# Expert rows fetched into the room of spent weights, eight slots in the expert loop, six of sixteen sums on TensorE

**Profile.** The page is one execution under the profiler, slowest core; times in us unless marked ns, Lnnn a source line. Parts: engine busy times, 40 slices in busy tenths (PEclk is TensorE's granted clock), DMA queues, the critical chain, the costliest instruction groups (busy, mean ns, idle before and its releaser), DMA issues.

```text
span 603.7 us, 13208 instructions
## 1 busy us (share of the span) xinstructions
PE 471.4 (78%) x3188; PEld 227.6 (38%) x3189; DVE 477.5 (79%) x1294; ACT 270.0 (45%) x626; POOL 240.7 (40%) x334
## 2 busy tenths in 40 slices
PE   0658778888887888888338999999999999999400
PEld 0112223223222222331213666666666656666300
DVE  4767889989999989954464788887888778887488
ACT  2117777767777767765103333333333333333100
POOL 7522235665666664454450323333333233333300
PEclk9999999979999979995559999999999999999955
DMA  3297455665656665564622222222222222221099
GB/s 106 61 295 227 143 184 182 188 195 163 193 188 189 183 190 172 182 214 134 223 104 66 92 86 85 83 83 69 89 86 76 79 89 81 90 90 44 16 353 328
DMA packets 84460, 86.05 MB, mean 143 GB/s; under 512 B 11178, under 2 KB 74689, under 8 KB 84417
## 3 DMA queue, kind: packets, MB, share of 16 engines
q1 hardware_dynamic: 76464, 67.95, 38.0%
q0 software_dynamic: 6864, 17.32, 7.9%
q10 hardware_dynamic: 1088, 0.26, 0.2%
HBM read 46.68 MB, written 27.93 MB: 124 GB/s over the span
## 4 chain that ended last, share of the span: by engine, by line
PE 52%; DVE 25%; DMA 7%; issue 5%; SPq 5%; ACT 3%; POOL 3%; ACTq 1%; DVEq 0%; POOLq 0%
PE bank L998 21%; DVE mx L706 11%; PE bank L1017 10%; PE bank L875 7%; PE bank L885 6%; DVE xs L847 4%; SPq L299 3%; PE bank L1008 3%; PE bank L1027 3%; DVE work L756 3%; ACT work L553 1%; DMA area<-in_ctx 1%; DMA yd<-work,idxc 1%; DMA work<-att_raw 1%; PE bank L966 1%
## 5 line engine op out<-in xcount | busy, mean ns | idle before, releaser
L706 DVE TENSOR_REDUCE mx<-bank 128x2 f32<-128x512 f32 x256 | 170.8, 678 | 15.2 <-PE bank L892 13.6
L553 ACT ACTIVATE work<-bank 128x512 f32<-128x512 f32 x256 | 150.5, 602 | 70.5 <-PE bank L885 66.5
L998 PE MATMUL bank<-wgu,work 128*128 x316 | 149.1, 594 | 2.3 <-ACT work L620 1.5
L528 POOL DMA_INDIRECT yd<-work,idxc x79 | 77.7, 984 | 177.5 <-DVE work L830 173.9
L885 PE MATMUL bank<-area 64*128 64x256 bf16 x512 | 102.9, 289 | 34.8 <-DVE mx L706 24.8
L892 PE MATMUL bank<-area 62*128 62x256 bf16 x512 | 108.1, 299 | 24.9 <-DMA area<-work 15.7
L875 PE MATMUL bank<-work 128*32 128x256 f32 x1024 | 89.1, 423 | 0.1
L1017 PE MATMUL bank<-wdn,work 128*128 x316 | 81.6, 381 | 2.0 <-ACT work L632 2.0
L885 PEld LDWEIGHTS bank<-area 64*128 64x128 bf16 x512 | 30.9, 96 | 123.5 <-ACT work L553 87.1
L620 ACT COPY work<-bank 128x256 f32<-128x256 f32 x79 | 29.4, 372 | 100.4 <-PE bank L1008 100.4
L820 DVE TENSOR_TENSOR work<-bank,area 128x512 f32<-128x512 f32 x79 | 54.7, 692 | 21.3 <-PE bank L998 18.2
(11 more groups left out here) (137 smaller groups left out, 517.2 us busy)
## 6 DMA issues: line engine op xcount, KB each, us to landing
area<-work SPq DMA_DIRECT2D x192, 64.0 KB
work<-xd SPq DMA_DIRECT2D x79, 136.0 KB, 2.1
wgu<-in_L_ffn_gate_up_proj SPq DMA_DIRECT2D x16, 512.0 KB, 4.1
area<-yd SPq DMA_DIRECT2D x16, 512.0 KB, 8.2
wdn<-in_L_ffn_down_proj SPq DMA_DIRECT2D x16, 256.0 KB, 4.6
att_raw<-area SPq DMA_DIRECT2D x16, 256.0 KB, 4.5
work<-att_raw SPq DMA_DIRECT2D x64, 64.0 KB
area<-_L_ffn_gate_up_proj_bias SPq DMA_DIRECT2D x8, 512.0 KB, 6.9
```

The source lines that it names most:

```text
L528: nc.gpsimd.indirect_dma_start(out=yd, out_offset=IndexOnAxis(idxc[:, slot:slot + 1], 0), in_=ysb[:, slot], in_offset=None, bounds_check=T ...
L553: nc.scalar.activation(prob[:, n % HEADS], ST[n % 2][:], ACT.Exp, scale=SCALE).then_inc(S["exp_ready"], 1)
L706: nc.vector.tensor_reduce(mx[:, t % 2, to:to + 2], S1[at % 2][:].rearrange("p (c l) -> p c l", c=2), AX.X, ALU.max).then_inc(S["max_ready" ...
L998: ins = nc.tensor.matmul(GU[slot % 2][:], xT[:, slot % 2, c * P:(c + 1) * P], wgu[:, e, c], start=(c == 0), stop=(c == HC - 1))
```

**Timings so far.**

- time, median of 3 runs: 606.87 us (603.3 to 613.63)
- the profiled execution: 605.57 us, its span 603.7 us
- busy, whole span: PE 471.4 us (78%), DVE 477.5 us (79%), ACT 270.0 us, POOL 240.7 us
- expert stage, first product to last scatter issued (timeline, chain): 320.8 to 568.95 us
- read-back `area<-yd`: 16 transfers of 512 KB
- output: 16 transfers of 128 KB

**Computes.**

```python
x = x + jnp.tanh(g_xattn[0]) * xattn(layernorm(x), ctx_2048, ctx_2048, gamma)   # 32 x 64 x 256, 8 heads
x = x + jnp.tanh(g_ffn[0]) * ffn(layernorm(x), ...)

# ffn: T = 2048 rows of 256, E = 16 experts, TOP_K = 4, D = 256, everything f32
logits = x @ router_weight.T + router_bias
top_val, top_idx = jax.lax.top_k(logits, TOP_K)
top_val = jax.nn.softmax(top_val, axis=-1)
router_scores = zeros_like(logits).at[arange(T)[:, None], top_idx].set(top_val)
gate_up = einsum('th,ehd->etd', x, gate_up_proj) + gate_up_proj_bias[:, None, :]
gate, up = minimum(gate_up[..., ::2], 7.0), clip(gate_up[..., 1::2], -7.0, 7.0)
out = einsum('etd,edh->eth', (up + 1.0) * gate * sigmoid(gate * 1.702), down_proj) + down_proj_bias[:, None, :]
out = (out * router_scores.T[:, :, None]).sum(axis=0)
```

**Change tried.** Four things are changed.

- The expert loop has eight slots for inputs, indices and scattered rows (four before); the loop body is eight tiles long. The slots of the PSUM and activation buffers stay at two.
- `tab_row` has one more word, the number of tiles that the routing filled. The read-back of `yd` waits only for that many scatters, and it stands behind all 79 input loads in SP's queue, as before. The scatters of the tiles beyond are waited for at the very end.
- The read-back goes into `wgu` of experts 0 to 14 and `wdn` of experts 0 and 1, one block of 1024 words a partition for each token tile, so all 16 have room at once; `wdn` of 2 and 3 holds diagonal matrices.
- Token tiles 1, 4, 7, 9, 12 and 15 are summed on PE: ACT writes four diagonal matrices with the gate weights, PE adds `ident @ xs` and four `diag @ yk` in PSUM, ACT copies the result into `xs`. VectorE keeps ten tiles.

```diff
-    YSLOTS = 12
+    XSLOTS = 8
+    SHARED = (1, 4, 7, 9, 12, 15)
...
-        yk = area[:].rearrange("p (s k f) -> p s k f", s=YSLOTS, k=TOPK)
+        diag = wdn[:, 2:4].rearrange("p e c (k q) -> p e (c k) q", q=P)
+        spent = [wgu[:, u].rearrange("p c f -> p (c f)") for u in range(NT - 1)]
+        spent.append(wdn[:, 0:2].rearrange("p e c f -> p (e c f)"))
+        yk = [words.rearrange("p (k f) -> p k f", k=TOPK) for words in spent]
...
-            for i in range(-1, 8):
-                body(i // 4, i % 4)
-            last = (MT - 1) // 4
-            with eng.Fori(2, last) as quarter:
-                for r in range(4):
-                    body(quarter, r)
-            for i in range(4 * last, MT + 2):
-                body(i // 4, i % 4)
...
+            for i in range(-1, 2 * XSLOTS):
+                body(i // XSLOTS, i % XSLOTS)
+            last = (MT - 1) // XSLOTS
+            with eng.Fori(2, last) as octet:
+                for r in range(XSLOTS):
+                    body(octet, r)
+            for i in range(XSLOTS * last, MT + 2):
+                body(i // XSLOTS, i % XSLOTS)
...
-                    if not isinstance(iq, int) or iq >= 1:
-                        sp.wait_ge(S["x_T"], i - 3)
-                        sp.wait_ge(S["dest_ready"], i - 3)
+                    xq, x = xtile(octet, r, -1)
+
+                    if not isinstance(i, int) or i >= XSLOTS:
+                        sp.wait_ge(S["x_T"], i - XSLOTS + 1)
+                        sp.wait_ge(S["dest_ready"], i - XSLOTS + 1)
...
-            for r in range(4):
-                sp.wait_ge(y_out[r], 16 * ((MT + 3 - r) // 4))
+            used = sp.value_load(tab_row[0:1, MT:MT + 1], min_val=TOK * TOPK // P, max_val=MT)
+            for x in range(XSLOTS):
+                sp.wait_ge(y_out[x], ((used + (XSLOTS - 1 - x)) >> 3) << 4)
             yv = yd.rearrange("(k t p) f -> t p k f", k=TOPK, p=P)
-            for u in range(YSLOTS):
-                sp.dma_start(yk[:, u], yv[u]).then_inc(yk_in[u], 16)
             for u in range(NT):
-                sp.wait_ge(S["fin_ready"], u + 1)
-                if u + YSLOTS < NT:
-                    sp.dma_start(yk[:, u], yv[u + YSLOTS]).then_inc(yk_in[u], 16)
+                sp.dma_start(yk[u], yv[u]).then_inc(yk_in[u], 16)
+            own = 0
+            for u in range(NT):
+                if u in SHARED:
+                    sp.wait_ge(S["fin_shared"], SHARED.index(u) + 1)
+                else:
+                    own += 1
+                    sp.wait_ge(S["fin_ready"], own)
                 sp.dma_start(tile_rows(out_rows, u), xs[:, u]).then_inc(fin_out, 16)
+            for x in range(XSLOTS):
+                sp.wait_ge(y_out[x], 16 * ((MT + XSLOTS - 1 - x) // XSLOTS))
...
+            act_e.wait_ge(S["wts_ready"], 1)
+
+            def diagonals(n):
+
+                u = SHARED[n]
+                if n >= 2:
+                    act_e.wait_ge(S["summed"], n - 1)
+                for k in range(TOPK):
+                    ins = nc.scalar.activation(diag[:, n % 2, k], ident[:], ACT.Copy, scale=wts[:, u, k:k + 1])
+                ins.then_inc(S["diag_ready"], 1)
+
+            diagonals(0)
+            diagonals(1)
+            for n, u in enumerate(SHARED):
+                act_e.wait_ge(S["summed"], n + 1)
+                nc.scalar.copy(xs[:, u], FB[n % 2][:, 0:H]).then_inc(S["fin_shared"], 1)
+                if n + 2 < len(SHARED):
+                    diagonals(n + 2)
...
-            for u in range(0, NT, 2):
-                for k in range(TOPK):
-                    for v in (u, u + 1):
...
+            mine = [u for u in range(NT) if u not in SHARED]
...
+                ins = nc.vector.scalar_tensor_tensor(xs[:, v], yk[v][:, k], wts[:, v, k:k + 1], xs[:, v], ALU.mult, ALU.add)
...
+            for n, u in enumerate(SHARED):
+                pe.wait_ge(yk_in[u], 16)
+                pe.wait_ge(S["diag_ready"], n + 1)
+                if n >= 2:
+                    pe.wait_ge(S["fin_shared"], n - 1)
+                nc.tensor.matmul(FB[n % 2][:, 0:H], ident[:], xs[:, u], start=True, stop=False)
+                for k in range(TOPK):
+                    ins = nc.tensor.matmul(FB[n % 2][:, 0:H], diag[:, n % 2, k], yk[u][:, k], start=False, stop=(k == TOPK - 1))
+                ins.then_inc(S["summed"], 1)
```

More of the change, by code:

```diff
@@ L80, in flamingo_gated_kernel @@
         PV, MVB, HB, RB = bank[4:8]
-        GU, XTB, ATB, YB = bank[0:2], bank[2], bank[3], bank[4:6]
+        GU, XTB, ATB, YB, FB = bank[0:2], bank[2], bank[3], bank[4:6], bank[6:8]
         wgu = sb("wgu", [P, E, HC, F2], F32)
@@ L107, in flamingo_gated_kernel @@
         SIDES = ((Q3, Q2, Q1, Q2, Q1, Q1), (K1, K1, K1, K2, K2, K3))
[L108 to L111, removed]
+        xt = work[:, 0:XSLOTS * PW].rearrange("p (s f) -> p s f", s=XSLOTS)
+        o = XSLOTS * PW
+        ysb = work[:, o:o + XSLOTS * H].rearrange("p (s f) -> p s f", s=XSLOTS)
+        o += XSLOTS * H
         xT = work[:, o:o + 2 * H].rearrange("p (s f) -> p s f", s=2)
@@ L173, in flamingo_gated_kernel @@
         word = sb("word", [1, MWORDS], F32)
-        tab_row = sb("tab_row", [1, MT], I32)
+        tab_row = sb("tab_row", [1, MT + 1], I32)
         tab_word = sb("tab_word", [1, MWORDS], I32)
-        idxc = sb("idxc", [P, 4], U32)
+        idxc = sb("idxc", [P, XSLOTS], U32)
         names = """passed x_in small_in w_in bias_in consts gates_ready wr_T wr_ready
@@ L183, in flamingo_gated_kernel @@
             x_T x_T_copied gu_ready act_T act_T_copied y_ready y_copied biased gate_ready sig_ready act_link
-            act_ready dest_ready wts_link wts_ready exp_w fin_ready zero_in x_in_next x_in_late setup_link sum_link""".split()
+            act_ready dest_ready wts_link wts_ready exp_w diag_ready summed fin_shared fin_ready zero_in x_in_next x_in_late setup_link sum_link""".split()
         S = {n: sem(n) for n in names}
@@ L191, in flamingo_gated_kernel @@
         sc_out = [sem(f"sc_out{i}") for i in range(2)]
-        xt_in = [sem(f"xt_in{i}") for i in range(4)]
-        y_out = [sem(f"y_out{i}") for i in range(4)]
-        yk_in = [sem(f"yk_in{i}") for i in range(YSLOTS)]
+        xt_in = [sem(f"xt_in{i}") for i in range(XSLOTS)]
+        y_out = [sem(f"y_out{i}") for i in range(XSLOTS)]
+        yk_in = [sem(f"yk_in{i}") for i in range(NT)]
         fin_out = sem("fin_out")
@@ L248, in chunk_loop, with etile, xtile, experts_of @@
         def chunk_loop(eng, body):
-            for i in range(-1, 8):
-                body(i // 4, i % 4)
-            last = (MT - 1) // 4
-            with eng.Fori(2, last) as quarter:
-                for r in range(4):
-                    body(quarter, r)
-            for i in range(4 * last, MT + 2):
-                body(i // 4, i % 4)
[L259 to L263, removed]
+            for i in range(-1, 2 * XSLOTS):
[6 more added lines that the diff above has]
+                body(i // XSLOTS, i % XSLOTS)
+        def etile(octet, r, lag):
+            a, x = divmod(r - lag, XSLOTS)
+            i = XSLOTS * octet + XSLOTS * a + x
+            return i, 2 * octet + 2 * a + x // 4, x % 4, (not isinstance(i, int)) or 0 <= i < MT
+        def xtile(octet, r, lag):
+            a, x = divmod(r - lag, XSLOTS)
+            return octet + a, x
         def tile_rows(rows, u):
             return rows[P * u:P * (u + 1)]
-        def experts_of(eng, quarter):
-            held_word = eng.value_load(tab_word[0:1, bass.ds(quarter, 1)], min_val=0, max_val=2 ** 24 - 1)
-            return lambda k: (held_word >> (4 * (k + 2))) & (E - 1)
+        def experts_of(eng, octet, r):
+            held_word = eng.value_load(tab_word[0:1, bass.ds(2 * octet + r // 4, 1)], min_val=0, max_val=2 ** 24 - 1)
+            return lambda k: (held_word >> (4 * (k - r + 2))) & (E - 1)
         block = stack.enter_context(nc.Block())
@@ L396, in _, with expert_loads @@
                 sp.wait_ge(sc_out[r], 16 * TOPK * NT // 2)
-            def expert_loads(quarter, r):
-                i, iq, slot, on = etile(quarter, r, -1)
+            def expert_loads(octet, r):
+                i, iq, slot, on = etile(octet, r, -1)
                 if on:
-                    if not isinstance(iq, int) or iq >= 1:
-                        sp.wait_ge(S["x_T"], i - 3)
-                        sp.wait_ge(S["dest_ready"], i - 3)
+                    xq, x = xtile(octet, r, -1)
+                    if not isinstance(i, int) or i >= XSLOTS:
+                        sp.wait_ge(S["x_T"], i - XSLOTS + 1)
+                        sp.wait_ge(S["dest_ready"], i - XSLOTS + 1)
                     row = sp.value_load(tab_row[0:1, bass.ds(i, 1)], min_val=0, max_val=ROWS - P)
-                    sp.dma_start(xt[:, slot], xd[bass.ds(row, P)]).then_inc(xt_in[slot], 16)
+                    sp.dma_start(xt[:, x], xd[bass.ds(row, P)]).then_inc(xt_in[x], 16)
             chunk_loop(sp, expert_loads)
-            for r in range(4):
```

(82 more changed lines are left out.)

**Forecast.** PE paces the expert stage, then a serial tail of read-back and VectorE sums with DMA full; VectorE from 568 plus 16 us gives 584.5, output near 586.5 against 603.7, 17 us less. Predicted 589.5 us, between 585 and 596.

**Outcome.** The kernel now needs 2.9% less time.

| | before | after |
|---|---|---|
| time, median of 4 runs | 607.32 us (603.3 to 613.63) | 588.54 us (587.86 to 589.28) |
| span of the profiled execution | 603.7 us | 587.5 us |

The ratio is 0.9712, with a 95% interval from 0.9662 to 0.9763. The forecast was 589.5 us.

A forecast was written before the change was run, and what follows sets the result against it.

The forecast's parts named there:

- The start of the read-back: In the tail: last used scatter lands near 550 us, so the read-back runs from 550 to about 575, mostly under dummy tiles.
- VectorE leaving the loop at 568 and summing for 16 us to 584.5: After the loop: some eleven tiles in place at 568, ten tiles cost 40 x 0.40 = 16 us, ending at 584.5.
- PE's six sums: After the loop: five f32 products a tile at 0.43 us, 2.2 us a tile, 13 us in all, 568 to 582.
- The forecast that PE isn't last: In the tail: PE's sums end at 582, before VectorE's at 584.5, with ACT's diagonals beside them.
- The feared half clock throughout: Tail rival: clock 0.50, six sums take 26 us; with serialized diagonals and copies, kernel about 607 us; within 2% given 0.11.
- The end came 2.8 us behind the last sum's end, not 2: At the kernel's end: output lands about 2 us after the last sum, near 586.5.
- The statement that eight slots remove no wait: Expert stage: PE, about 3 us a tile, has no wait that eight slots remove; only room for SP to run ahead.
- the forecast of 17 us less: Whole span: end near 586.5 against a span of 603.7, 17 us less.

**Why the prediction was right on the time, and where it missed.**

The main cause of the gain is that the read-back of 8.4 MB now runs under the expert products of unused tiles, together with less summing on VectorE behind them: from the last scatter's issue to the end the kernel before took 34.75 us and the changed one 17.73. Each part alone shows why both are needed. With the read-back again waiting for all scatters and the sums still split, this tail stayed 35.02 us, because 8.4 MB in and 2.1 MB out at about 348 GB/s need 30 us; DMA was full from 566 us almost to the end at 596, and the chain of waits ran through the last transfer (1.3 us of this tail was a last sum on PE at half clock). With the early read-back kept and all sums put back on VectorE it was 26.71 us, because VectorE's 64 multiply-adds need 25.4. Together: 17.7. In the tail the early read-back alone is worth 8.0 us, the split of the sums alone nothing, and the split on top of the early read-back 9.0. The whole kernel went from 607.32 to 588.54 us. Room for all 16 blocks at once, the third part of the change, was there in all these kernels and not tried apart.

- The start of the read-back, forecast near 550 us from the few bytes that the last scatters carried, was right: the first transfer was issued at 550.38 us and DMA was full from 552.
- VectorE leaving the loop at 568 and summing for 16 us to 584.5 was right: 568.83 to 584.74. It found every tile in place, with no idle time before any sum. That these points of time agree to under 1 us is partly luck: the expert stage began its third product 3.3 us later than in the trace before, and the loop was 2.5 us shorter. (568 and 16 make 584, not 584.5; nothing hangs on it.)
- PE's six sums, put at 13 us and ending by 582, ran from 568.23 to about 581.4 at full clock, 2.16 us a tile. The forecast that PE isn't last held. The feared half clock throughout did not come: PE had been busy up to 568 us and the granted clock was 1.00 right through its sums. With the late read-back, where PE stood idle first, only the first sum and the last ran at 0.50 for most of their length, their eight products in 3.62 and 3.18 us against 1.89.
- The end came 2.8 us behind the last sum's end, not 2.
- The statement that eight slots remove no wait, and that nothing is to be expected of them, was wrong. It looked at the trace before, where an unused tile's scatter landed in 2.1 us. Under the read-back that takes 5 to 6 us, though the tile scatters nothing. With four slots again, all else kept, VectorE waited 6.0 us for scatters, PE's clock fell to 0.50 in the gap, the loop was 9.6 us longer and the kernel took 596.59 us, ratio 0.9853. With eight slots but inputs only four tiles ahead it took 589.57 us, beside 590.88 of the changed kernel measured next to it, so it is the slots of the scatters that count. The eight slots thus bring no gain of their own in the tail; they keep the early read-back from giving some 7 us back (249.32 us against the 242.23 of the loop before).
- Two terms were left out of the sum and nearly cancel in the profiled executions. The loop became 2.5 us shorter (239.7 against 242.23). Part of it is the turns of the loop, that is, the passages from one run through its body to the next: a turn put about 0.16 us between two products in the kernel before (17 turns) and about 0.2 us in the changed one (7 turns), some 1.4 us in all. The rest is one stall of the kernel before at 486 to 493 us: a scatter took 3.29 us to land, VectorE waited for it, and two expert products came 3.70 and 3.66 us after the ones before them in place of 3.02, some 1.1 us lost. So the four slots had cost PE a little already there, against the forecast. Lines of the kernel before, a chain of waits and VectorE's waits from 330 to 560 us:

```profile
482.63 3.29 DMA yd<-work,idxc
...
DVE idxc L817 <- DMA yd<-work,idxc: 2.3, 2, 1.4
```

Against this gain, the stretch from the first to the third product took 9.90 us in place of 5.89, since the clock was at 0.50 until 329 us in this trace. Without either term the forecast of 17 us less stood on the tail alone, where 17.0 was measured; that the whole time (588.54 us for the 589.5 forecast) agrees as well is luck in these two terms.

On the slow scatter the Trainium skill bears, page "DMA: Bandwidth & Descriptors", section "Queues, rings and completion order": each DMA engine takes turns between its queue rows by packets, and a completion increment is a write that lands only after every earlier write of that engine, across its queues. The page states the second of these for transfers that SP or ACT issue; if it holds for a scatter of GpSimd's too, an empty scatter's completion has to stand behind read-back writes. The traces agree in direction, a median of 2.1 us without the read-back and of 5.9 us with it; no run here separates the turns from the ordering.

**What to carry to other kernels.**

A tail in which a full DMA and a full engine are about equally long has to be shortened on both sides at once. Here 30 us of transfers stood beside 25 us of sums: fewer sums alone gave nothing, earlier transfers alone gave 8 us, and both together 17. Where the work that a bound on sizes makes needless can't be skipped, what only waits for the needed part can run under it, and buffers that only the needed part reads are room for it (here the weights of experts 0 to 14, while the unused tiles go by those of expert 15). When a transfer is moved under other work, look at every small transfer that this work waits on and give it slots for its landing time under a full DMA, not for the one in the old trace.

**What the runs showed of the hardware that was not expected.**

A scatter all of whose rows are out of bounds has a landing time too, and it grows with the load. The medians of the kernel before from 540 us on and of the changed kernel from 552 to 573 us (issues, us to landing), first before, then after. In the kernel before the six issued from 556 us on, all of them empty, have a median of 2.1 us too; all seven of the changed kernel are empty:

```profile
yd<-work,idxc POOLq DMA_INDIRECT x11, 2.1
```

```profile
yd<-work,idxc POOLq DMA_INDIRECT x7, 5.9
```

PE's clock at the start of the expert stage differs between launches and between kernels in which this part is almost the same: in the kernel before and in the ones with all sums on VectorE or with the late read-back the first products ran at full clock, in the four other traces one or two of them ran wholly or partly at half, which moved the third product by 1.5 to 4 us. Stretches of the changed kernel:

```profile
320.00:323.00 3.00, 2.85 (x4) 1.30 (x5) 0.00 (x0) 0.00 (x0) 0.00 (x0) 0.50 0.44 128
...
329.00:332.00 3.00, 2.48 (x10) 1.24 (x9) 2.10 (x6) 1.07 (x3) 0.00 (x0) 0.97 0.16 46
```

Both traces of the changed kernel had it, but two kernels with the same eight-slot loop did not, so it isn't shown to come from the change; what sets it stays open. The Trainium skill, page "TensorE: Matmul & The Clock Gate", section "Part 1: The HAM clock gate", has the number of matmuls at the low clock differ between runs of one kernel. The two traces of the changed kernel agree: its first two products took 3.78 and 3.78 us in one, 3.02 and 3.67 us in the other.
